# A fused lookup, product and residual kernel: first weight blocks in halves, and the third pair's input loaded ahead of the lookup table

## The chip, the cores and the metric

The kernel runs on one core of a Trainium2 chip. A core has TensorE (matrix products), VectorE, ScalarE and GpSimd (elementwise work), and SyncE, which here only issues DMAs. The engines run side by side, each through its own list of instructions in order, and wait for one another by semaphores. The metric is the device time of one execution in microseconds: the median of three runs is 536.0 us (535.99 to 536.07).

## The reference

`x` is 128 batches of 64 x 1024 in float32. Each batch picks one of 16 matrices of 64 x 64 by its index, multiplies x by it from the left, then multiplies by a 1024 x 1024 int8 weight with a scale for each column, and adds a bias and x itself:

```python
def _L0_cond_ref(x, condition, weights):
    W = weights[condition]
    return jnp.einsum('bct,bcd->bdt', x, W)

def _L0_ffn_ref(x, w_q, scale, bias):
    w = w_q.astype(jnp.float16) * scale[None, :]
    out = jnp.einsum('bsi,io->bso', x, w)
    return out + bias

x = x + _L0_ffn_ref(_L0_cond_ref(x, itok_B_0_15, L0_cond_weights), L0_ffn_w_q, L0_ffn_scale, L0_ffn_bias)
```

## The kernel before, in words

The two products are done in the other order, which gives the same result: first x by the weight, then the picked 64 x 64 matrix by that. Two batches make a pair of 128 rows, and there are 64 pairs, numbered from 0. For a pair:

- SyncE loads x as `xq` (four buffers, four DMAs of 128 KB called quarters).
- VectorE transposes it to `xt` (lines 683, 696), so that the 1024 inputs lie on partitions in 8 blocks of 128.
- ScalarE copies it to `xt_hi` in a form of 32 bits that TensorE takes in one pass (lines 484, 525), and GpSimd forms the remainder `xt_lo = xt - xt_hi` (lines 365, 421). Pair 2 has buffers of its own, borrowed from the end of the kernel: in the profile they are named `end_g`.
- TensorE does stage 2: for each block k and each half h of 512 output columns, `xt_hi` and `xt_lo` by `w`, added up in `g_ps` (lines 820, 862; later pairs 833 and 840). A pair has 2 x 8 x 2 = 32 matmuls of 128x512.
- ScalarE copies `g_ps` to `gg` (line 515), VectorE writes the remainder into the other half of the rows (line 689, `g_low`), and TensorE does stage 3 with the picked matrix `cw` (line 911). The rest adds bias and x and stores.

Weights: the int8 blocks arrive in `wq_words`. VectorE multiplies a block by the scale, spread over partitions in `o_ps`, into `w16` (line 705, `scale_w`), and ScalarE widens that into `w` (line 520, `widen`). The lookup table goes to `parts` in three copies side by side, high, low, high: GpSimd writes the two high ones (line 430), VectorE the low one (line 737), and ScalarE picks from it (line 508).

The order of each engine is written out by hand. The first pairs are the opening: TensorE runs warming matmuls on zeros (`keep_warm`, line 857) while the first data arrive, then goes through pairs 0 and 1 together, block by block. Pair 2 uses the `g_ps` buffers of pair 0, so its first matmul waits for the pieces of `gg` of the first half of pair 0, from ScalarE and VectorE (`s_ghi`, `s_glo`, both 2). Stage 3 of pair 0 stands within stage 2 of pair 2, behind `S3_LATE` blocks. VectorE's order between is: weight products and transposes of pairs 0 and 1, transpose of pair 2, low part of the table, transpose of pair 3, four `gg` pieces of pair 0.

Of the kernel before, what the change touches and what calls it, by code (L numbers as in the profile page):

```python
# [5 lines left out]
def cond_ffn_residual(  # L6
# [51 lines left out]
    DMA = 16  # L58
    WARM = (5, 11)

    PIECES = [slice(0, 2), slice(2, KT // 2), slice(KT // 2, KT)]
    THIRD = 2
    S3_LATE = 4
    WQ_BLOCKS = [(0, 2), (2, 4), (4, KT)]
    WQ_BLOCK_OF = [n for n, (lo, hi) in enumerate(WQ_BLOCKS) for _ in range(lo, hi)]
# [76 lines left out]
    with ctx:  # L142
# [6 lines left out]
        def sem(name):  # L149
            return ctx.enter_context(nc.semaphore(name))  # L150
# [53 lines left out]
        s_w16 = sem("w16_ready")  # L204
        s_w = sem("w_ready")
        s_idle = sem("idle_zeroed")
        s_thi = sem("table_high_ready")
# [57 lines left out]
        def _(sp):  # L265
# [39 lines left out]
            for g in GROUPS:  # L305
                load_half(1, g, BACK, s_xq[1])
            for b in range(BP):
                sp.dma_start(table[rows(b), :, :], cond_w).then_inc(s_table, DMA)
            sp.dma_start(cond_sb[:, :], cond.rearrange("(a b) -> a b", a=1)).then_inc(s_cond, DMA)
            load_quarters(2, 2)  # L310
            load_quarters(3, 3)
# [49 lines left out]
        def _(pool):  # L361
# [63 lines left out]
            for n in range(len(PIECES)):  # L425
                first_low(0, n)
                first_low(1, n)
            pool.wait_ge(s_table, BP * DMA)
            for at in (0, 2 * D):
                nc.gpsimd.tensor_copy(parts[:, :, at:at + D], table[:, :, :]).then_inc(s_thi, 1)  # L430
            take_low(2, THIRD)
            nc.gpsimd.memset(ones[:, :], ONE).then_inc(s_ones, 1)
            pool.wait_ge(s_bias, DMA)
# [47 lines left out]
        def _(act):  # L481
# [30 lines left out]
            def g_high(pair, two, h):  # L512
                act.wait_ge(s_g, HALVES * pair + h + 1)
                for b in range(BP):
                    nc.scalar.activation(gg[two][b][rows(b), cols(h)], g_ps[two][h][rows(b), :], ACT.Copy  # L515
                                         ).then_inc(s_ghi, 1)

            def widen(k):
                act.wait_ge(s_w16, k + 1)
                nc.scalar.activation(w[:, k, :], w16[:, k, :], ACT.Copy).then_inc(s_w, 1)  # L520
# [28 lines left out]

            widen(0)  # L550
            first_high(0, 0)
            widen(1)
            first_high(1, 0)
# [7 lines left out]
            widen(5)  # L561
            widen(6)
            widen(7)
            take_high(2, THIRD)

# [92 lines left out]
        def _(dve):  # L658
# [34 lines left out]
            def first_turn(pair, n):  # L693
# [5 lines left out]
                ).then_inc(s_xt if n == len(PIECES) - 1 else s_first[pair]["xt"], 1)  # L699

            def scale_w(k):
                if k == 0:
                    dve.wait_ge(s_scale_ps, HALVES)
                dve.wait_ge(s_wq[WQ_BLOCK_OF[k]], DMA * NQ)
                nc.vector.tensor_tensor(w16[:, k, :], wq_sb[:, k, :], o_ps[1][:, :], ALU.mult).then_inc(s_w16, 1)
# [13 lines left out]

            scale_w(0)  # L720
            first_turn(0, 0)
            scale_w(1)
            first_turn(1, 0)
# [6 lines left out]
            first_turn(1, 2)  # L730
            for k in range(5, KT):
                scale_w(k)
            dve.wait_ge(s_xtlo, 1)
            transpose(2, 2, 0, 0)
            dve.wait_ge(s_table, BP * DMA)
            dve.wait_ge(s_thi, 1)
# [80 lines left out]
        def _(pe):  # L817
# [40 lines left out]

            def first_part(pair, part, k):
                pe.wait_ge(s_w, k + 1)  # L860
                for h in range(HALVES):
                    nc.tensor.matmul(g_ps[pair][h][:, :], part[pair][:, k, :], w[:, k, cols(h)],  # L862
                                     start=(k == 0 and part is xt_hi), stop=False)
# [14 lines left out]
            def opening():  # L878
                keep_warm(WARM[0])
                spread_scale()  # L880
                keep_warm(WARM[1])

                pe.wait_ge(s_first[0]["xt_hi"], 1)
                first_part(0, xt_hi, 0)
                pe.wait_ge(s_first[0]["xt_lo"], 1)
                first_part(0, xt_lo, 0)
                first_part(0, xt_hi, 1)
                first_part(0, xt_lo, 1)
                pe.wait_ge(s_first[1]["xt_hi"], 1)
                pe.wait_ge(s_first[1]["xt_lo"], 1)  # L890
                first_blocks(1, 0)
                first_blocks(1, 1)
                for pair in range(TWO):
                    pe.wait_ge(s_first[pair]["xt_hi"], 2)
                    pe.wait_ge(s_first[pair]["xt_lo"], 2)
                    first_blocks(pair, 2)
                for pair in range(TWO):
                    first_blocks(pair, 3)
                for pair in range(TWO):
                    pe.wait_ge(s_xthi, pair + 1)  # L900
                    pe.wait_ge(s_xtlo, pair + 1)
                    first_blocks(pair, 4)
                for pair in range(TWO):
                    first_blocks(pair, 5)

                for pair in range(TWO):
                    first_blocks(pair, 6)
                    first_blocks(pair, 7)
# [27 lines left out]
            def period(pair, s, r):  # L936
# [9 lines left out]
                if isinstance(pair, int) and pair == 2:  # L946
                    pe.wait_ge(s_ghi, BP)
                    pe.wait_ge(s_glo, BP)
                    stage2(0, 0, range(S3_LATE), THIRD)
                    stage3(0, 0)  # L950
                    stage2(0, 0, range(S3_LATE, KT), THIRD)
                    stage2(0, 1, x_two=THIRD)
# [72 lines left out]
```

## Time and profile before

| | before |
|---|---|
| median of 3 runs | 536.0 us |
| the profiled execution's own time | 535.98 us |
| its span in the profile | 534.3 us |
| TensorE busy | 528.5 us, 99% |
| VectorE busy | 447.9 us, 84% |
| ScalarE busy | 455.9 us, 85% |
| GpSimd busy | 420.8 us, 79% |

Times in the profile count from the start of the span. A busy time is a sum over instructions. Matmuls overlap in the pipeline: one is listed with some 0.40 us, while the next starts 0.233 us later. An idle time stands in brackets with the event that ended it.

### The profile page before, as it was taken

To read this page: it belongs to the slowest core of one execution; us is meant where nothing else is said; L and a number is where in the kernel's file an instruction comes from. 1 tells how busy PE (TensorE), PEld (TensorE's weight loads), DVE (VectorE), ACT (ScalarE), POOL (GpSimd) and SP (SyncE) were. 2 spreads that over 40 slices of the span, in tenths; PEclk is the share of its full clock that TensorE was granted. 3 is DMA by queue.
4 is the path that set the end of the run, shared out by engine and by line. 5 is a ranking of instruction groups with operands and counts; after the bars stand their busy time and mean duration, and the time that the engine had idled before them with its cause. 6 is when DMAs were issued, how large, how long until landed. Compare 5 with 4: busy or idle time off the path is not lost.

```text
span 534.3 us, 9054 instructions
## 1 busy us (share of the span) xinstructions
PE 528.5 (99%) x2351; PEld 347.0 (65%) x2351; DVE 447.9 (84%) x555; ACT 455.9 (85%) x711; POOL 420.8 (79%) x268
## 2 busy tenths in 40 slices
PE   8999999999999999999999999999999999999997
PEld 4787666666666666666666666666666666666664
DVE  7888888888888888888888889888898888888874
ACT  6799898898888988988988988999989999898661
POOL 3548888787787887787887888899988999878783
PEclk9999999999999999999999999999999999999999
DMA  6987988877877778878779777788788797886756
GB/s 183 246 186 197 219 183 197 198 178 210 207 180 201 180 183 226 180 192 200 173 200 224 170 195 189 182 215 186 184 206 215 197 202 187 213 204 147 191 118 237
DMA packets 58764, 103.94 MB, mean 195 GB/s; under 512 B 6609, under 2 KB 41682, under 8 KB 58738
## 3 DMA queue, kind: packets, MB, share of 16 engines
q1 hardware_dynamic: 49058, 71.13, 42.5%
q0 software_dynamic: 8640, 31.46, 35.2%
q10 hardware_dynamic: 1040, 1.05, 0.6%
q8 instruction: 11, 0.18, 0.2%
q14 instruction: 15, 0.12, 0.1%
HBM read 69.01 MB, written 34.60 MB: 194 GB/s over the span
## 4 chain that ended last, share of the span: by engine, by line
PE 97%; ACTq 1%; ACT 1%; DVE 0%; issue 0%; DVEq 0%; POOL 0%; POOLq 0%
PE g_ps L833 40%; PE g_ps L840 38%; PE o_ps L911 11%; PE g_ps L820 8%; PE g_ps L931 0%; ACTq L543 0%; ACTq L537 0%; PE g_ps L862 0%; DVE gg L689 0%; ACT L548 0%; ACT w L520 0%; POOL xt_lo L421 0%; DVEq L142 0%; ACT gg L515 0%; ACT xt_hi L525 0%
## 5 line engine op out<-in xcount | busy, mean ns | idle before, releaser
L833 PE MATMUL g_ps<-w,xt_hi 128*128 128x512 f32 x928 | 245.5, 407 | 0.0
L840 PE MATMUL g_ps<-w,lo 128*128 128x512 f16 x928 | 211.1, 380 | 0.0
L689 DVE TENSOR_TENSOR gg<-g_ps,gg 64x512 fp32r<-64x512 f32 x248 | 170.8, 689 | 43.3 <-ACT gg L515 36.9
L833 PEld LDWEIGHTS g_ps<-w,xt_hi 128*128 128x128 f32 x928 | 174.6, 188 | 44.1
L515 ACT ACTIVATE gg<-g_ps 64x512 fp32r<-64x512 f32 x248 | 146.0, 589 | 51.8 <-PE g_ps L833 44.4
L380 POOL TENSOR_TENSOR res<-res,bias_bc 128x1024 f32<-128x1024 f32 x60 | 129.5, 2159 | 62.0 <-DVE res L717 61.7
L840 PEld LDWEIGHTS g_ps<-w,lo 128*128 128x128 f16 x928 | 84.1, 98 | 108.7 <-issue 16.0
L717 DVE TENSOR_TENSOR res<-o_ps,low 64x1024 f32<-64x1024 f32 x120 | 146.7, 1222 | 5.0 <-ACT low L532 1.4
L371 POOL TENSOR_TENSOR lo<-xt,xt_hi 128x1024 f16<-128x1024 f32 x58 | 146.0, 2517 | 2.1 <-ACT xt_hi L484 1.8
L532 ACT ACTIVATE low<-o_ps 64x1024 f32<-64x1024 f32 x124 | 125.2, 1010 | 6.1 <-PE o_ps L911 4.6
L683 DVE STREAM_TRANSPOSE xt<-xq 128x1024 f32<-128x1024 f32 x62 | 77.2, 1245 | 24.2 <-POOL xq L387 22.0
L387 POOL TENSOR_SCALAR xq<-xq,factor 128x1024 f32<-128x1024 f32 x58 | 73.4, 1265 | 2.3 <-DVE factor L675 2.3
L384 POOL DMA_DIRECT2D res<-in_x_dram x60 | 52.2, 869 | 19.2 <-DVE factor L675 18.3
L911 PE MATMUL o_ps<-gg,cw 128*128 128x512 f32 x248 | 67.2, 393 | 0.1
L484 ACT ACTIVATE xt_hi<-xt 128x1024 fp32r<-128x1024 f32 x61 | 64.8, 1062 | 1.5
L503 ACT ACTIVATE size<-xq 128x1024 bf16<-128x1024 f32 x58 | 61.3, 1057 | 1.3
L911 PEld LDWEIGHTS o_ps<-gg,cw 128*128 128x128 f32 x248 | 46.4, 188 | 11.4 <-issue 0.7
L494 ACT ACTIVATE cw<-parts,inverse 128x128 fp32r x112 | 38.8, 393 | 1.3
L820 PE MATMUL g_ps<-w,xt_hi 128*128 128x512 f32 x76 | 30.2, 398 | 0.0
L820 PE MATMUL g_ps<-w,xt_lo 128*128 128x512 f32 x76 | 30.1, 396 | 0.0
L673 DVE TENSOR_SCALAR inverse<-clamped 128x2 int32<-128x2 int32 x29 | 17.9, 618 | 1.0
L820 PEld LDWEIGHTS g_ps<-w,xt_hi 128*128 128x128 f32 x76 | 14.3, 188 | 3.4
(55 smaller groups left out, 171.1 us busy)
## 6 DMA issues: line engine op xcount, KB each, us to landing
out_dram<-res SPq DMA_DIRECT2D x61, 512.0 KB, 3.2
xq<-in_x_dram SPq DMA_DIRECT2D x240, 128.0 KB, 4.0
res<-in_x_dram POOLq DMA_DIRECT2D x60, 512.0 KB, 5.6
wq_words<-in_x_dram SPq DMA_DIRECT2D x2, 512.0 KB, 6.5
xq<-out_dram SPq DMA_DIRECT2D x8, 128.0 KB, 3.6
res<-in_x_dram SPq DMA_DIRECT2D x2, 512.0 KB, 5.3
xq<-in_x_dram SPq DMA_DIRECT2D x12, 64.0 KB, 2.3
out_dram<-wq_words SPq DMA_DIRECT2D x3, 256.0 KB, 3.8
```

The lines of the kernel that those rows point to most:

```text
L371: nc.gpsimd.tensor_tensor(lo16[two][:, :, :], xt[two][:, :, :], xt_hi[two][:, :, :].bitcast(fp32), ALU.subtract).then_inc(s_xtlo, 1)
L380: nc.gpsimd.tensor_tensor(res[t][:, :], res[t][:, :], bias_bc[:, :], ALU.add).then_inc(s_biased, 1)
L387: nc.gpsimd.tensor_scalar(xq[s][:, :, :], xq[s][:, :, :], factor[:, s:s + 1], 1.0, ALU.mult, ALU.mult).then_inc(s_xs, 1)
L515: nc.scalar.activation(gg[two][b][rows(b), cols(h)], g_ps[two][h][rows(b), :], ACT.Copy).then_inc(s_ghi, 1)
L532: nc.scalar.activation(low[rows(b), :], o_ps[b][rows(1 - b), :], ACT.Copy).then_inc(s_low, 1)
L683: nc.vector.transpose(xt[two][:, :, :].rearrange("p j (q c) -> p q j c", c=Q), xq[s][:, :, :].rearrange("p q (j t) -> p q j t", t=Q)).then ...
L689: nc.vector.tensor_tensor(gg[two][b][rows(1 - b), cols(h)], g_ps[two][h][rows(b), :], gg[two][b][rows(b), cols(h)].bitcast(fp32), ALU.subtract
L717: nc.vector.tensor_tensor(total[rows(b), :], o_ps[b][rows(b), :], low[rows(b), :], ALU.add).then_inc(s_both, 1)
L820: last = nc.tensor.matmul(g_ps[two][h][:, :], part[two if x_two is None else x_two][:, k, :], w[:, k, cols(h)], start=(k == 0 and part is ...
L833: last = nc.tensor.matmul(g_ps[two][h][:, :], xt_hi[two][:, k, :], w[:, k, cols(h)], start=(first and k == 0), stop=(not first and k == KT ...
L840: last = nc.tensor.matmul(g_ps[two][h][:, :], lo16[two][:, k, :], w16[:, k, cols(h)], start=(first and k == 0), stop=(not first and k == K ...
L911: return nc.tensor.matmul(o_ps[b][:, cols(h)], cw[two][b][:, :], gg[two][b][:, cols(h)], start=True, stop=True)
```

## The change

Weight blocks 0 and 1 are multiplied and widened in halves of 512 columns, with semaphores of their own for the first halves (`scale_first`, `widen_first`). TensorE's first matmuls wait for halves, its order in the opening changes a little, and it does 9 instead of 11 warming matmuls before them. The load of pair 2 is issued before that of the table. Pair 2 is transposed ahead of the product of block 7 on VectorE and copied ahead of the widening of block 7 on ScalarE. On GpSimd both table copies stand behind the remainder of pair 2. Stage 3 of pair 0 stands behind six instead of four blocks of pair 2.

```diff
-    WARM = (5, 11)
+    WARM = (5, 9)
+    FIRST_S3_LATE = 6
@@ SyncE
+            load_quarters(2, 2)
             for b in range(BP):
                 sp.dma_start(table[rows(b), :, :], cond_w).then_inc(s_table, DMA)
             sp.dma_start(cond_sb[:, :], cond.rearrange("(a b) -> a b", a=1)).then_inc(s_cond, DMA)
-            load_quarters(2, 2)
@@ GpSimd
-            pool.wait_ge(s_table, BP * DMA)
-            for at in (0, 2 * D):
+            def table_high(at):
+                pool.wait_ge(s_table, BP * DMA)
                 nc.gpsimd.tensor_copy(parts[:, :, at:at + D], table[:, :, :]).then_inc(s_thi, 1)
+
             take_low(2, THIRD)
+            table_high(0)
+            table_high(2 * D)
@@ ScalarE
+            def widen_first(k, h):
+                act.wait_ge(s_w16_first if h == 0 else s_w16, k + 1)
+                nc.scalar.activation(w[:, k, cols(h)], w16[:, k, cols(h)], ACT.Copy
+                                     ).then_inc(s_w_first if h == 0 else s_w, 1)
...
-            widen(0)
+            widen_first(0, 0)
             first_high(0, 0)
-            widen(1)
+            widen_first(0, 1)
+            widen_first(1, 0)
+            widen_first(1, 1)
             first_high(1, 0)
...
             widen(6)
+            take_high(2, THIRD)
             widen(7)
-            take_high(2, THIRD)
@@ VectorE
+            def scale_first(k, h):
+                dve.wait_ge(s_scale_ps, h + 1)
+                dve.wait_ge(s_wq[WQ_BLOCK_OF[k]], DMA * NQ)
+                nc.vector.tensor_tensor(w16[:, k, cols(h)], wq_sb[:, k, cols(h)], o_ps[1][:, cols(h)], ALU.mult
+                                        ).then_inc(s_w16_first if h == 0 else s_w16, 1)
...
-            scale_w(0)
+            scale_first(0, 0)
             first_turn(0, 0)
-            scale_w(1)
+            scale_first(0, 1)
+            scale_first(1, 0)
+            scale_first(1, 1)
...
-            for k in range(5, KT):
-                scale_w(k)
+            scale_w(5)
+            scale_w(6)
             dve.wait_ge(s_xtlo, 1)
             transpose(2, 2, 0, 0)
+            scale_w(7)
             dve.wait_ge(s_table, BP * DMA)
             dve.wait_ge(s_thi, 1)
@@ TensorE
-                first_part(0, xt_hi, 1)
-                first_part(0, xt_lo, 1)
+                for h in range(HALVES):
+                    first_part(0, xt_hi, 1, [h])
+                    first_part(0, xt_lo, 1, [h])
                 pe.wait_ge(s_first[1]["xt_hi"], 1)
+                first_part(1, xt_hi, 0)
+                first_part(1, xt_hi, 1)
                 pe.wait_ge(s_first[1]["xt_lo"], 1)
-                first_blocks(1, 0)
-                first_blocks(1, 1)
+                first_part(1, xt_lo, 0)
+                first_part(1, xt_lo, 1)
...
-                for pair in range(TWO):
-                    pe.wait_ge(s_xthi, pair + 1)
-                    pe.wait_ge(s_xtlo, pair + 1)
-                    first_blocks(pair, 4)
-                for pair in range(TWO):
-                    first_blocks(pair, 5)
+                pe.wait_ge(s_xthi, 1)
+                pe.wait_ge(s_xtlo, 1)
+                first_blocks(0, 4)
+                pe.wait_ge(s_xthi, 2)
+                first_part(1, xt_hi, 4)
+                first_blocks(0, 5)
+                pe.wait_ge(s_xtlo, 2)
+                first_part(1, xt_lo, 4)
+                first_blocks(1, 5)
...
-                    stage2(0, 0, range(S3_LATE), THIRD)
+                    stage2(0, 0, range(FIRST_S3_LATE), THIRD)
                     stage3(0, 0)
-                    stage2(0, 0, range(S3_LATE, KT), THIRD)
+                    stage2(0, 0, range(FIRST_S3_LATE, KT), THIRD)
```

The places in each engine's order on which the times of the change depend follow. On ScalarE, at the start of the opening, the kernel before has (w16 is a weight block before widening, xt0 and xt1 are the transposed pairs 0 and 1):

```order
L548 ACT_TABLE_LOAD
L548 ACTIVATE table_load<-idle 128x1
L520 ACTIVATE w<-w16 128x1024
L525 ACTIVATE xt_hi0<-xt0 128x256
L520 ACTIVATE w<-w16 128x1024
L525 ACTIVATE xt_hi1<-xt1 128x256
```

The changed kernel has at the same place:

```order
L559 ACT_TABLE_LOAD
L559 ACTIVATE table_load<-idle 128x1
L526 ACTIVATE w<-w16 128x512
L536 ACTIVATE xt_hi0<-xt0 128x256
L526 ACTIVATE w<-w16 128x512 x3
L536 ACTIVATE xt_hi1<-xt1 128x256
```

Half a block stands ahead of the first piece of pair 0, and three halves instead of one whole block ahead of that of pair 1. On GpSimd, at the end of the opening, the kernel before has (xt_lo1 from xt1 in 128x512 is the last piece of pair 1, end_g1 the remainder of pair 2):

```order
L421 TENSOR_TENSOR xt_lo0<-xt0,xt_hi0 128x512
L421 TENSOR_TENSOR xt_lo1<-xt1,xt_hi1 128x512
L430 CAST parts<-table 128x16x64 x2
L365 TENSOR_TENSOR end_g1<-xt0,end_g0 128x1024
L432 MEMSET ones 128x128
```

The changed kernel has:

```order
L424 TENSOR_TENSOR xt_lo0<-xt0,xt_hi0 128x512
L424 TENSOR_TENSOR xt_lo1<-xt1,xt_hi1 128x512
L368 TENSOR_TENSOR end_g1<-xt0,end_g0 128x1024
L433 CAST parts<-table 128x16x64 x2
L438 MEMSET ones 128x128
```

The two copies of the table moved behind the remainder of pair 2. On VectorE, from the last products of the opening to the first gg pieces, the kernel before has (xt0 from xq2 is the transpose of pair 2, xt1 from xq3 that of pair 3):

```order
L705 TENSOR_TENSOR w16<-wq_words,o_ps1 128x1024 x3
L683 STREAM_TRANSPOSE xt0<-xq2 128x4x8x32
L737 TENSOR_TENSOR parts<-table,parts 128x16x64
L683 STREAM_TRANSPOSE xt1<-xq3 128x4x8x32
L689 TENSOR_TENSOR gg0_0<-g_ps0_0,gg0_0 64x512
L689 TENSOR_TENSOR gg0_1<-g_ps0_0,gg0_1 64x512
```

The changed kernel has:

```order
L722 TENSOR_TENSOR w16<-wq_words,o_ps1 128x1024 x2
L696 STREAM_TRANSPOSE xt0<-xq2 128x4x8x32
L722 TENSOR_TENSOR w16<-wq_words,o_ps1 128x1024
L757 TENSOR_TENSOR parts<-table,parts 128x16x64
L696 STREAM_TRANSPOSE xt1<-xq3 128x4x8x32
L702 TENSOR_TENSOR gg0_0<-g_ps0_0,gg0_0 64x512
L702 TENSOR_TENSOR gg0_1<-g_ps0_0,gg0_1 64x512
```

One product moved behind the transpose of pair 2. The low part of the table, which waits for GpSimd's first copy, stands ahead of the transpose of pair 3 and the gg pieces in both.

## Rows read from the trace of the kernel before

**Rows 1.** The page: busy time and share of each engine, and the chain by engine.

```profile
PE 528.5 (99%) x2351; PEld 347.0 (65%) x2351; DVE 447.9 (84%) x555; ACT 455.9 (85%) x711; POOL 420.8 (79%) x268
...
PE 97%; ACTq 1%; ACT 1%; DVE 0%; issue 0%; DVEq 0%; POOL 0%; POOLq 0%
```

**Rows 2.** Timeline of TensorE: start, length, line, operation, count, idle before and its end.

```profile
4.30 2.92 PE L857 MATMUL o_ps<-idle 128*128 128x512 f16 x11
7.52 0.73 PE L862 MATMUL g_ps<-w,xt_hi 128*128 128x512 f32 x2 [0.30 <-ACT xt_hi L525]
8.41 0.73 PE L862 MATMUL g_ps<-w,xt_lo 128*128 128x512 f32 x2 [0.16 <-POOL xt_lo L421]
...
23.48 2.11 PE L820 MATMUL g_ps<-w,end_g 128*128 128x512 f32 x8 [0.35 <-DVE gg L689]
```

**Rows 3.** Timeline of TensorE's weight loads, one per matmul, in the warming.

```profile
1.74 0.15 PEld L857 LDWEIGHTS o_ps<-idle 128*128 128x128 f16 x1 [0.27 <-issue]
2.16 0.15 PEld L857 LDWEIGHTS o_ps<-idle 128*128 128x128 f16 x1 [0.28 <-issue]
...
5.11 1.61 PEld L857 LDWEIGHTS o_ps<-idle 128*128 128x128 f16 x8 [0.24 <-issue]
```

**Rows 4.** Timeline of ScalarE, opening and the start of pair 2.

```profile
6.12 1.04 ACT L520 ACTIVATE w<-w 128x1024 fp32r<-128x1024 f16 x1
7.07 0.40 ACT L525 ACTIVATE xt_hi<-xt 128x256 fp32r<-128x256 f32 x1
7.37 1.04 ACT L520 ACTIVATE w<-w 128x1024 fp32r<-128x1024 f16 x1
...
11.55 0.61 ACT L525 ACTIVATE xt_hi<-xt 128x512 fp32r<-128x512 f32 x1
...
19.07 1.06 ACT L484 ACTIVATE end_g<-xt 128x1024 fp32r<-128x1024 f32 x1 [1.38 <-DVE xt L683]
21.30 2.44 ACT L515 ACTIVATE gg<-g_ps 64x512 fp32r<-64x512 f32 x4 [1.17 <-PE g_ps L820]
```

**Rows 5.** Timeline of VectorE, opening and the start of pair 2.

```profile
4.63 1.22 DVE L705 TENSOR_TENSOR w<-wq_words,o_ps 128x1024 f16<-128x1024 int8 x1 [1.63 <-DMA wq_words<-in_L_ffn_w_q_dram]
5.77 0.44 DVE L696 STREAM_TRANSPOSE xt<-xq 128x256 f32<-128x256 f32 x1
...
12.52 0.71 DVE L696 STREAM_TRANSPOSE xt<-xq 128x512 f32<-128x512 f32 x1 [0.24 <-DMA xq<-in_x_dram]
13.15 3.45 DVE L705 TENSOR_TENSOR w<-wq_words,o_ps 128x1024 f16<-128x1024 int8 x3
17.79 1.25 DVE L683 STREAM_TRANSPOSE xt<-xq 128x1024 f32<-128x1024 f32 x1 [1.19 <-DMA xq<-in_x_dram]
18.96 1.18 DVE L737 TENSOR_TENSOR parts<-table,parts 128x1024 fp32r<-128x1024 f32 x1
20.06 1.24 DVE L683 STREAM_TRANSPOSE xt<-xq 128x1024 f32<-128x1024 f32 x1
21.93 2.85 DVE L689 TENSOR_TENSOR gg<-g_ps,gg 64x512 fp32r<-64x512 f32 x4 [0.62 <-ACT gg L515]
```

**Rows 6.** Timeline of GpSimd, the end of the opening.

```profile
15.62 2.03 POOL L430 CAST parts<-table 128x1024 fp32r<-128x1024 f32 x2 [0.28 <-DMA table<-in_L_cond_weights_dram]
20.28 2.40 POOL L365 TENSOR_TENSOR end_g<-xt,end_g 128x1024 fp32r<-128x1024 f32 x1 [2.62 <-ACT end_g L484]
22.62 0.21 POOL L432 MEMSET ones<- 128x128 bf16 x1
```

**Rows 7.** Timeline of SyncE's DMA issues: the table, then the loads of pairs 2 and 3.

```profile
10.82 1.19 SPq L308 DMA_DIRECT2D table<-in_L_cond_weights_dram x2
...
12.58 3.64 SPq L271 DMA_DIRECT2D xq<-in_x_dram x8
```

**Rows 8.** Landing times, 8 to 18 us: first line 271's, then line 287's.

```profile
DMA to landing us min/median/max: 3.5/4.0/4.6
DMA to landing us min/median/max: 2.0/2.1/2.2
```

More of the change, by code:

```diff
@@ L205, in cond_ffn_residual @@
         s_w = sem("w_ready")
+        s_w16_first = sem("w16_first_half_ready")
+        s_w_first = sem("w_first_half_ready")
         s_idle = sem("idle_zeroed")
@@ L699, in first_turn @@
                 ).then_inc(s_xt if n == len(PIECES) - 1 else s_first[pair]["xt"], 1)
+            def scale_first(k, h):
[3 more added lines that the diff above has]
+                                        ).then_inc(s_w16_first if h == 0 else s_w16, 1)
             def scale_w(k):
-                if k == 0:
-                    dve.wait_ge(s_scale_ps, HALVES)
                 dve.wait_ge(s_wq[WQ_BLOCK_OF[k]], DMA * NQ)
@@ L857, in keep_warm, with first_part @@
                     nc.tensor.matmul(o_ps[0][:, cols(0)], idle[:, 0:P], idle[:, :], start=True, stop=True)
-            def first_part(pair, part, k):
-                pe.wait_ge(s_w, k + 1)
-                for h in range(HALVES):
+            def first_part(pair, part, k, halves=range(HALVES)):
+                for h in halves:
+                    if k < TWO and h == 0:
+                        pe.wait_ge(s_w_first, k + 1)
+                    else:
+                        pe.wait_ge(s_w, k + 1)
                     nc.tensor.matmul(g_ps[pair][h][:, :], part[pair][:, k, :], w[:, k, cols(h)],
```

## The prediction, written before the changed kernel ran

> **What bounds the kernel now.** I read the page's busy shares first, then the chain that ended last, then TensorE's timeline with its idle times, and last the timelines of the four engines that feed it in the first 26 us. The page shows TensorE busy for 528.5 of 534.3 us, and 97% of the chain is TensorE [rows 1]. So the time is one long row of matmuls, and a change can only move its start, the idle gaps in it, or the matmuls themselves. The matmuls are the same in number apart from two warming ones, and the change is confined to the opening, so the question is when TensorE starts real work and when it passes from the opening (pairs 0 and 1) to pair 2. The timeline of TensorE gives three idle times to look at [rows 2]: 0.30 us before the first real matmul at 7.52, which ends with ScalarE's xt_hi; 0.16 us at 8.41, which ends with GpSimd's xt_lo; and 0.35 us at 23.48, where pair 2 begins, which ends with VectorE's gg (line 689). Nothing behind 23.48 is a wait for an event fixed in time: what the other engines do there follows from TensorE's own results, so a shift at 23.48 is carried to the end.
>
> **The opening, worked out: 0.43 us earlier.** ScalarE is bound by its own table load until 6.12, when the first widening begins; the next instruction starts 0.95 later, at 7.07, and the one after it 0.30 later, at 7.37 [rows 4]. VectorE's first product starts at 4.63 and its transpose at 5.77 [rows 5]; with half the columns the transpose starts near 5.2 and is done before 5.7, so VectorE does not hold ScalarE's xt_hi. The halved widening is not in the trace. Half of the 0.95 pitch is 0.48 and is the lower end; the 128x512 copy of ScalarE at 11.55 took 0.61, and less the 0.09 by which the next one starts before the modelled end it is 0.52. I take 0.52, the nearer row. xt_hi of pair 0 then starts at 6.64 instead of 7.07, 0.43 earlier (0.47 at the lower end), the first matmul comes at 7.09, and GpSimd's xt_lo, which follows it, lets TensorE go on at 8.41 - 0.43 = 7.98. The second matmul of pair 0 waits for the second half of block 0, which ScalarE ends near 6.94 + 0.61 = 7.55; that lies inside the wait for xt_lo and costs nothing. Two fewer warming matmuls of about 0.21 [rows 3] end the warming at 6.79, again 0.30 ahead of the first real one, so they neither delay nor help. ScalarE has three halves where one whole block stood: xt_hi of pair 1 starts at 6.94 + 3 x 0.52 = 8.50, 0.18 later than 7.37 + 0.95 = 8.32. VectorE has 0.24 of idle at 12.52 [rows 5] that swallows its own extra starts (0.1 to 0.2 us). TensorE reads pair 1 only after six more matmuls from 7.98, near 9.5, with xt_hi done at 8.9. Its new order (both high blocks of pair 1 before the low ones, the last piece of pair 1 split) asks for xt_lo later and changes no number of matmuls: value nothing, a gain of 0.1 at most. Blocks 5 and 6 are untouched. If the change ended here, everything would be 0.43 us earlier.
>
> **Pair 2 and the table, worked out: pair 2 begins later.** This is the term that decides. In the kernel before, VectorE gets to the gg pieces in this order: transpose of pair 2 at 17.79, low part of the table at 18.96, transpose of pair 3 at 20.06, and gg at 21.93 after 0.62 of idle [rows 5]. GpSimd made both table copies at 15.62 to 17.65, in a hole ahead of xt_lo of pair 2 (named end_g) at 20.28 [rows 6]. So the copy that VectorE's table instruction waits for was ready long before it was asked for. In the new order of GpSimd xt_lo of pair 2 stands first, and VectorE's table instruction and the transpose of pair 3 and the gg pieces stand behind the copy that follows it. The new chain runs over four engines, and its start is the transpose of pair 2 at a time T.
>
> T: VectorE has products 5 and 6 from 13.15, at a pitch of (3.45 - 1.18)/2 = 1.135, and is free at 15.42 [rows 5]; that is the lower end. The load of pair 2 is issued from 10.82 instead of 12.58 [rows 7]. In the kernel before, it let the transpose go at 17.79, so a load moved by 1.76 lets it go at 16.03. But it now has the table's place in the queue, 512 KB in place of 512 KB, and the table had landed at 15.62. The slowest of these loads took 4.6 us to land [rows 8], which from the fourth issue at 10.82 + 3 x 0.46 = 12.20 is 16.8, the upper end. I take 15.6, by the table's landing, which is the nearest row.
>
> From T on: transpose to start of ScalarE's copy 19.07 - 17.79 = 1.28; that copy to start of xt_lo 20.28 - 19.07 = 1.21; xt_lo to GpSimd's next instruction 22.62 - 20.28 = 2.34; the first copy of the table, half of 2.03 and some, 1.05, and 0.10 to hand over (0.03 from VectorE to ScalarE and 0.15 from ScalarE to GpSimd in these rows); the low part of the table to the next 20.06 - 18.96 = 1.10; the transpose of pair 3 1.25; first gg piece to TensorE's restart 23.48 - 21.93 = 1.55. The sum is 9.88, and 15.6 + 9.88 = 25.48. TensorE had restarted at 23.48, so it is 2.00 us late. Its own last matmul of the opening ends at 23.13 - 0.43 = 22.70, so the idle time of 0.35 becomes 2.8. The gain of the opening is swallowed by it, since the restart does not depend on it.
>
> Other edits of this part. Product 7 stands behind the transpose: it ends near 15.6 + 1.25 + 1.18 = 18.0 and its widening near 19.05; TensorE wants block 7 of pair 0 twelve matmuls of 0.24 [rows 2] before the end of the opening, near 19.8. It is 0.7 in time; if T is at its upper end it is 0.4 late, which then lies in front of the long wait and costs nothing. The table now lands where pair 2 did, near 17.8, while GpSimd asks at 20.4: nothing. The first gg copy of ScalarE (21.30 before [rows 4]) comes 0.4 earlier and is no longer what VectorE waits for. Stage 3 of pair 0 after twelve instead of eight matmuls (0.244 each in [rows 2]) is asked at 25.48 + 2.9 = 28.4, and the four gg pieces (2.85 [rows 5]) are there at 26.8, before which the cw pieces are picked: no wait, and with eight there would have been none either. Behind it VectorE keeps its order. It and TensorE are both 2.0 late, so the distances between them, and those of GpSimd, which waits for both, stay as they were.
>
> **Sum.** The profiled run took 535.98 us, which is the median 536.0 shown. 535.98 + 2.00 = 537.98. With T between 15.42 and 16.03 it is 537.8 to 538.4, and with the slowest landing 539.2. The opening adds nothing to it.
>
> **Rivals.**
> *The clock falls in the new gap.* The 128x512 warming matmuls at 1.33 to 5.1 stand 0.43 apart, and from 5.11 on 0.21 apart [rows 3]: TensorE ran at the lower of its levels (1.2 GHz) after standing idle, and at 2.4 GHz after some work. The kernel before has no gap over 0.35 us after that, so it can't show what 2.8 us does. If the array falls back there, it runs at half pace for as long as at the start, 5.11 - 1.33 = 3.8 us, and loses 1.9: 537.98 + 1.9 = 539.9. For it: the gap is the longest of the run. Against it: the 0.35 gap and the 0.30 one left the pitch at 0.21 to 0.24. The Trainium skill, "TensorE: Matmul & The Clock Gate", section "Part 1: The HAM clock gate", says that the array's default is the half rate and that an array left idle is put back to it. By that rule taken by itself the sum would be 539.9; no row here shows a gap of this length, so I leave it a rival.
>
> *Faster: the chain is not in the way.* If GpSimd came to the table copy by 18.0, VectorE would be at gg at 21.5, TensorE would restart 0.43 earlier with its 0.35 gap, and the time would be 535.98 - 0.43 = 535.5. It decides from a copy of the table before xt_lo of pair 2. The order of the new GpSimd has xt_lo first, and this could only come from xt_lo taking no time; every one in the trace takes 2.4 [rows 6]. The smaller form, an xt_lo that runs quicker while VectorE is idle, would have to give 1 us back to bring the time within 537.0.
>
> *Late landing.* The four quarters of pair 2 land at 16.8, as the slowest did: restart at 26.7, 539.2. For it: the loads of pair 1 are under way at the same time. Against it: the first of these were there after 2.0 to 2.2 us [rows 8].
>
> *No gain at the front.* The half widening might bring nothing. That costs 0.43 in the opening and is covered by the wait at pair 2: still 538.0. So it is no rival for the time, only for its explanation.
>
> **Chances.** The forecast 0.78 (its own range 537.6 to 538.5); the clock 0.09, late landing 0.04, faster 0.05, and a chain quick enough for no difference 0.04. A measurement of this kernel can tell about 0.2%, 1.07 us, so up to 537.07 is the same. Slower is 0.78 + 0.09 + 0.04 = 0.91; same 0.04; faster 0.05. The range is 537.3 to 539.3: it leaves out the clock's full price (0.09) and the two quicker cases (0.09), and takes in the late landing and a part of a clock loss.
>
> **What would show it.** TensorE's first g_ps matmul near 7.1 and the one after xt_lo near 8.0; its idle before the first matmul of pair 2 between 2.6 and 3.2 us and put down to VectorE's gg; the transpose of pair 2 near 15.6, the table copies on GpSimd from 20.4 instead of 15.6, VectorE's table instruction near 21.5 after some 3 us of idle, gg from 23.9; no new idle times after it. The forecast is wrong if the table copies start before xt_lo of pair 2, if VectorE's table instruction waits for less than a microsecond, or if matmuls behind the gap stand 0.43 apart.

## The result: slower, by more than three times the forecast

| | before | after |
|---|---|---|
| median of 5 runs | 535.99 us (535.94 to 536.07) | 542.43 us (541.18 to 542.69) |
| ratio, 95% interval | | 1.0113 (1.0102 to 1.0124) |
| profiled execution's own time | 535.98 us | 541.31 us |
| its span | 534.3 us | 539.6 us |
| TensorE busy | 528.5 us, 99% | 530.1 us, 98% |

The forecast was 538.0 us with a range up to 539.3. The direction came out as forecast and the size did not: the kernel lost 6.4 us where 2.0 were expected. The runs of after also lie further apart (1.5 us) than those of before (0.13 us): two at 541.2 to 541.3 with a mean granted clock of 0.996, three at 542.4 to 542.7 with 0.993 or 0.994. The profiled run is one of the two quicker. The clock itself will turn out to be one of the causes.

The waits of TensorE over the whole changed kernel are now two large ones beside the start (engine and tile, what it waited for, us in total, times, longest):

```profile
PE g_ps L840 <- DVE gg L702: 3.6, 1, 3.6
PE o_ps L877 <- DVE idle L672: 1.3, 1, 1.3
PE o_ps L940 <- ACT gg L521: 1.0, 1, 1.0
```

Its timeline in after shows where they stand (start, length, engine, line, operation, count, idle before). This answers to [rows 2]:

```profile
7.10 1.02 PE L885 MATMUL g_ps<-w,xt_hi 128*128 128x512 f32 x2
7.99 0.73 PE L885 MATMUL g_ps<-w,xt_lo 128*128 128x512 f32 x2
...
26.35 4.58 PE L840 MATMUL g_ps<-w,end_g 128*128 128x512 f32 x12 [3.63 <-DVE gg L702]
30.76 1.09 PE L940 MATMUL o_ps<-gg,cw 128*128 128x512 f32 x4
...
36.36 0.40 PE L840 MATMUL g_ps<-w,xt_hi 128*128 128x512 f32 x1
...
50.70 1.16 PE L940 MATMUL o_ps<-gg,cw 128*128 128x512 f32 x4 [1.01 <-ACT gg L521]
51.70 0.40 PE L840 MATMUL g_ps<-w,xt_hi 128*128 128x512 f32 x1
```

Set beside the same instructions of before, these starts show the delay growing in three steps. Pair 2 began at 23.48 [rows 2] and begins at 26.35: 2.87 late. In the kernel before the first matmul of pair 3 and the one behind stage 3 of pair 3 stood here:

```profile
31.95 0.40 PE L820 MATMUL g_ps<-w,xt_hi 128*128 128x512 f32 x1
...
46.34 0.40 PE L820 MATMUL g_ps<-w,xt_hi 128*128 128x512 f32 x1
```

So pair 3 is 36.36 - 31.95 = 4.41 late, another 1.54 that is no wait but slow matmuls: twelve of pair 2 took 4.58 us. At 51.70 the delay is 51.70 - 46.34 = 5.36, another 0.95, which is the wait ahead of 50.70. From there on nothing is added: the spans differ by 539.6 - 534.3 = 5.3. The three terms are 2.87, 1.54 and 0.95. The row at 50.70 names ScalarE's gg, but ScalarE had done its pieces of that half by 48.86; VectorE's ended at 50.60, and it is these that TensorE waited for:

```profile
47.65 1.21 ACT L521 ACTIVATE gg<-g_ps 64x512 fp32r<-64x512 f32 x2
...
49.19 1.41 DVE L702 TENSOR_TENSOR gg<-g_ps,gg 64x512 fp32r<-64x512 f32 x2
```

The feeding engines show the first term. GpSimd and then VectorE in after, to be read beside [rows 6] and [rows 5]:

```profile
18.15 2.40 POOL L368 TENSOR_TENSOR end_g<-xt,end_g 128x1024 fp32r<-128x1024 f32 x1 [2.62 <-ACT end_g L490]
20.49 2.04 POOL L433 CAST parts<-table 128x1024 fp32r<-128x1024 f32 x2
...
15.67 1.25 DVE L696 STREAM_TRANSPOSE xt<-xq 128x1024 f32<-128x1024 f32 x1 [0.22 <-DMA xq<-in_x_dram]
16.84 1.18 DVE L722 TENSOR_TENSOR w<-wq_words,o_ps 128x1024 f16<-128x1024 int8 x1
21.64 1.96 DVE L757 TENSOR_TENSOR parts<-table,parts 128x1024 fp32r<-128x1024 f32 x1 [3.62 <-POOL parts L433]
23.53 1.23 DVE L696 STREAM_TRANSPOSE xt<-xq 128x1024 f32<-128x1024 f32 x1
24.79 2.85 DVE L702 TENSOR_TENSOR gg<-g_ps,gg 64x512 fp32r<-64x512 f32 x4
```

The copies stand behind the remainder of pair 2, VectorE waits 3.62 us for the first, and then its table instruction takes 1.96 us, where it took 1.18 in [rows 5]. GpSimd's second copy runs until 22.53, beside it.

The granted clock by stretches (stretch, length, TensorE busy and matmuls, clock, DMA share, GB/s) shows the second term:

```profile
22.00:26.00 4.00, 0.71 (x4) 1.00 1.05 234
26.00:29.00 3.00, 2.65 (x7) 0.58 0.57 177
29.00:30.00 1.00, 1.00 (x4) 0.54 0.00 0
30.00:40.00 10.00, 10.00 (x44) 1.00 0.61 167
```

1.00 is 2.4 GHz and 0.50 is 1.2 GHz; 0.58 and 0.54 are means over stretches that hold both. After 3.63 us in which it stood idle, TensorE ran pair 2 at the lower level to almost 30.

For the opening this column shows nothing: it prints 1.00 from 1 to 4 us too, where the warming matmuls stand 0.43 apart, as those of pair 2 do up to 29.76. There the lower level is read from that distance alone.

### The profile page after: what moved, and what is told of

It reads as the page before. It is cut to its first block, busy times and chain, and to the rows that moved or that the text cites. A ratio compares the mean times of both kernels' runs of the same rounds, so it can differ in the third digit from the quotient of the medians.

```text
span 539.6 us, 9059 instructions
## 1 busy us (share of the span) xinstructions
PE 530.1 (98%) x2349; PEld 348.2 (65%) x2349; DVE 449.0 (83%) x557; ACT 456.6 (85%) x713; POOL 421.3 (78%) x268
## 3 DMA queue, kind: packets, MB, share of 16 engines
q10 hardware_dynamic: 1040, 1.05, 0.6%
## 4 chain that ended last, share of the span: by engine, by line
PE 92%; SPq 2%; ACT 1%; issue 1%; DVE 1%; POOL 1%; DMA 1%; ACTq 1%; DVEq 0%; POOLq 0%
PE g_ps L853 40%; PE g_ps L860 37%; PE o_ps L940 10%; PE g_ps L840 4%; SPq L290 1%; SPq L287 1%; DMA xq<-in_x_dram 1%; ACTq L493 0%; ACT gg L521 0%; DVE xt L696 0%; POOL end_g L368 0%; PE g_ps L960 0%; ACT low L543 0%; DVE gg L702 0%; SPq L274 0%
## 5 line engine op out<-in xcount | busy, mean ns | idle before, releaser
L840 PE MATMUL g_ps<-w,xt_lo 128*128 128x512 f32 x70 | 27.7, 395 | 0.0
```

The lines of the kernel that those rows point to most:

```text
L840: last = nc.tensor.matmul(g_ps[two][h][:, :], part[two if x_two is None else x_two][:, k, :], w[:, k, cols(h)], start=(k == 0 and part is ...
```

## Experiments

The theory after reading both traces: the late table copy costs 2.0, GpSimd's second copy beside VectorE's instruction 0.8, the clock 1.5 or more, and the wait at 50.7 about 1. Its rivals: that part of the loss lies in the halves, the load order or ScalarE's order; that the matmuls of pair 2 are slow for their data; that VectorE's instruction is slow for the place of its data. The kernels were timed in three sets, each with the kernel before in it, which took 535.95 us every time. One run of each kernel has a trace.

### Both table copies first again (copies_first)

```diff
-            take_low(2, THIRD)
             table_high(0)
             table_high(2 * D)
+            take_low(2, THIRD)
```

> The changed kernel with GpSimd's two table copies ahead of the remainder of pair 2 (xt_lo into end_g), all else as changed. Theory (the loss is the late first table copy and what follows from the long idle time of TensorE): copies at 17.8 to 19.9, VectorE's table instruction near 18.9 (1.2 to 2.0 long), transpose of pair 3 to 22.0, pair 2 starts on TensorE at 23.1 to 23.6 with under 1 us of idle, the clock stays at 2.4 GHz, time 535.6 to 536.2. Rival (halves, load order or the ScalarE order are to blame for part of it): 537 or more.

Measured: 536.11 us (535.73 to 536.28, 10 runs), ratio 1.0002 (0.9992 to 1.0012). One line moved on GpSimd takes the whole loss away, to within 0.2 us. The halves, the load order and ScalarE's order cost nothing net. They don't show their gain either: pair 2 started at 23.76, a little behind what was expected, since the table now lands later and VectorE's instruction was slow here too. TensorE, GpSimd and VectorE in copies_first:

```profile
23.76 3.04 PE L840 MATMUL g_ps<-w,end_g 128*128 128x512 f32 x12 [1.00 <-DVE gg L702]
...
17.93 2.02 POOL L433 CAST parts<-table 128x1024 fp32r<-128x1024 f32 x2 [1.76 <-DMA table<-in_L_cond_weights_dram]
19.91 3.36 POOL L368 TENSOR_TENSOR end_g<-xt,end_g 128x1024 fp32r<-128x1024 f32 x1
...
19.07 1.96 DVE L757 TENSOR_TENSOR parts<-table,parts 128x1024 fp32r<-128x1024 f32 x1 [0.51 <-POOL parts L433]
```

VectorE's 1.96 lies beside the second copy, and then GpSimd's remainder takes 3.36 instead of 2.40, beside the rest of VectorE's instruction. Each is held up by the other.

### One copy first, one behind (one_copy_first)

```diff
-            take_low(2, THIRD)
             table_high(0)
+            take_low(2, THIRD)
             table_high(2 * D)
```

> The changed kernel with GpSimd's first table copy ahead of the remainder of pair 2 and the second behind it. Theory: VectorE's table instruction near 18.9, transpose of pair 3 done by 22, pair 2 starts on TensorE at 23.1 to 23.5, time 535.5 to 536.0. Rival (something else in the change costs part of the 6 us): 537 or more.

Measured: 537.97 us (537.36 to 540.25, 7 runs), ratio 1.0046 (1.0029 to 1.0063). The expectation missed, and the time alone would have spoken for the rival. The trace says otherwise:

```profile
19.11 2.39 POOL L368 TENSOR_TENSOR end_g<-xt,end_g 128x1024 fp32r<-128x1024 f32 x1
21.45 2.03 POOL L433 CAST parts<-table 128x1024 fp32r<-128x1024 f32 x1
...
19.25 3.34 DVE L757 TENSOR_TENSOR parts<-table,parts 128x1024 fp32r<-128x1024 f32 x1 [1.08 <-POOL parts L433]
...
25.33 4.58 PE L840 MATMUL g_ps<-w,end_g 128*128 128x512 f32 x12 [2.62 <-DVE gg L702]
```

VectorE's table instruction started beside the remainder and took 3.34 us: it ended 1.1 us after GpSimd's 21.50, which is about its length alone (1.18 in [rows 5]), so it waited for GpSimd to end. The copy behind took 2.03 in place of 1.05. So the size of the hold depends on what GpSimd started just before. Four of the seven runs, all with a mean clock of 1.00, lie at 537.4 to 538.0, and three with 0.996 or 0.997 at 540.0 to 540.3: the same kernel loses some 2.5 us more when the clock falls.

### The second copy kept away (second_copy_waits)

```diff
             table_high(0)
+            pool.wait_ge(s_tlo, 1)
             table_high(2 * D)
```

> The changed kernel; GpSimd's second table copy also waits until VectorE has written the low part, so the two never run side by side. Theory (VectorE's table instruction took 1.96 instead of 1.18 us because GpSimd's second copy ran beside it): it takes 1.18 here, pair 2 starts near 25.55 instead of 26.35. If the clock then stays up and the slow index loads of ScalarE are not hit, the time is 538.0 to 538.3, which is the prediction on record; if the clock still falls in the idle time of 2.9, 539.3 to 541. Rival (the instruction is slow for the place of its data): 1.96 again and 541 to 542.7.

Measured: 540.46 us (538.18 to 541.05, 4 runs), ratio 1.0088 (1.0071 to 1.0105). VectorE and TensorE in the profiled run, which took 538.18:

```profile
21.74 1.23 DVE L758 TENSOR_TENSOR parts<-table,parts 128x1024 fp32r<-128x1024 f32 x1 [3.62 <-POOL parts L433]
...
25.71 3.04 PE L841 MATMUL g_ps<-w,end_g 128*128 128x512 f32 x12 [2.86 <-DVE gg L703]
```

The instruction takes 1.23 us on the same data once GpSimd is idle, so the rival on its data falls. In this run the clock stayed at 1.00, and the time is the one on record. In the other three it was 0.997 and they took 540.4 to 541.1. Only the first has a trace, so the idle time of the other three isn't known; it is the same kernel, and the clock fell in three runs and not in the fourth.

### The gap filled (gap_filled)

```diff
+                if isinstance(pair, int) and pair == 2:
+                    keep_warm(14)
                 pe.wait_ge(s_xthi, pair + 1)
                 pe.wait_ge(s_xtlo, pair + 1)
```

> The changed kernel with 14 matmuls on zeros (3.0 us) put in front of the waits of pair 2, where TensorE stands idle; they write a bank of o_ps that is free there. Theory (the long idle time makes the clock fall to 1.2 GHz and that costs 1.5 to 2.8 us): pair 2 starts at 26.35 as before, granted clock 1.00 all through, the runs agree within 0.3 us, time 539.8, or 538.9 if the slow index loads of ScalarE are not hit. Rival (the slow matmuls after the gap come from their data or the memory, not from the idle time): the first twelve matmuls of pair 2 again take 4.6 us and the time stays at 541 to 542.7.

Measured: 539.06 us (538.78 to 539.18, 4 runs), ratio 1.0056 (1.0040 to 1.0073). TensorE, and its clock by stretches:

```profile
22.55 3.20 PE L877 MATMUL o_ps<-idle 128*128 128x512 f16 x14
26.64 3.05 PE L840 MATMUL g_ps<-w,end_g 128*128 128x512 f32 x12 [0.90 <-DVE gg L702]
...
26.00:29.00 3.00, 2.35 (x10) 1.00 0.69 184
```

Fourteen more matmuls make the kernel 3.4 us faster than after. The same twelve matmuls, on the same data and after an even later start (26.64, where 26.35 was expected), take 3.05 instead of 4.58 us, so their slowness came from the idle time. The runs agree within 0.4 us again. The wait at stage 3 of pair 3 is gone too, which makes it a consequence of the slow stretch and not a term of its own.

### That wait by itself (numbers_early)

ScalarE reads the two table indices of a pair into registers before it picks. In after the two reads for pair 3 were slow. Here are those of after, then the same two of before (min, median and max in ns, first and last start):

```profile
L493 ACTq TENSOR_LOAD <-cond_sb x2: 944/992/1040, 39.3 to 40.6; - x2
```

```profile
L487 ACTq TENSOR_LOAD <-cond_sb x2: 272/275/278, 34.9 to 35.5; - x2
```

```diff
             pick(2, 0, table_numbers(2))
+            numbers_three = table_numbers(3)
...
+                if isinstance(pair, int) and pair == 3:
+                    numbers = numbers_three
-                if not (isinstance(pair, int) and pair in ENDS):
+                elif not (isinstance(pair, int) and pair in ENDS):
                     numbers = table_numbers(pair)
```

> The changed kernel; ScalarE reads the two table indices of pair 3 right behind those of pair 2, before it takes down stage 3 of pair 1, instead of behind that. Theory (two index loads of 1.04 and 0.94 us, in the time of GpSimd's adding DMA, made ScalarE 0.95 late, and that came out as the wait of 1.01 at 50.7): no wait there, 0.9 to 1.0 less in runs with the same clock: 540.3 to 541.8, median near 541.5. Rival (the wait at 50.7 comes from VectorE or from the transfers being late): the wait of about 1 us stays and the time is 541.2 to 542.7.

Measured: 541.26 us (540.69 to 542.23, 4 runs), ratio 1.0105 (1.0088 to 1.0122). One of the four, at 542.23, lies above what was expected. The profile has no idle time of TensorE behind 26.67, though the clock fell as in after:

```profile
26.67 4.59 PE L843 MATMUL g_ps<-w,end_g 128*128 128x512 f32 x12 [3.97 <-DVE gg L705]
...
28.00:30.00 2.00, 2.00 (x6) 0.50 0.25 76
```

From the start of pair 2 to the end it takes 539.0 - 26.67 = 512.3 us, against 539.6 - 26.35 = 513.3 in after: 0.9 less. So the slow reads were what made ScalarE late, and this the 0.95.

Why they were slow isn't settled, but the traces show when. GpSimd issues a DMA that adds x to the result, for 60 of the 64 pairs. In after the two reads began 1.8 and 3.1 us behind such an issue, at 37.58; in before 0.6 and 1.2 us behind it, and took 0.28. In numbers_early they stand ahead of the issue and took 0.28 as well. In the whole trace of before, all 28 reads that began 1.25 to 3.5 us behind one took over 0.4 us, and 3 of the other 100 did. Over all thirteen traces it is 385 of 389, and 36 of the other 1275. With the clock up in gap_filled, the first of the two took 0.27 and the second 0.63, without a wait of TensorE: the slow stretch moved both further into that time. No run changed the transfer alone.

### The order of GpSimd alone, in the kernel before (pool_order_only)

```diff
+            take_low(2, THIRD)
             pool.wait_ge(s_table, BP * DMA)
             for at in (0, 2 * D):
                 nc.gpsimd.tensor_copy(parts[:, :, at:at + D], table[:, :, :]).then_inc(s_thi, 1)
-            take_low(2, THIRD)
```

> The kernel before with one edit: GpSimd's two table copies behind the remainder of pair 2. Theory: the same chain from the later transpose at 17.79: remainder 20.28 to 22.62, first copy to 23.7, VectorE's table instruction 1.96 long beside the second copy, transpose of pair 3 to 26.9, pair 2 starts at 28.3 to 28.5, 4.9 late, after 5.3 of idle; the clock falls in every run (1.5 to 2.8) and the wait behind it (about 1) may come: 542.4 to 544.7, so this edit alone is worse than the whole change. Rival (the loss needs the new load order or the halves): under 541.

Measured: 543.53 us (542.76 to 543.60, 4 runs), ratio 1.0137 (1.0120 to 1.0154). Pair 2 starts at 28.49:

```profile
28.49 3.75 PE L820 MATMUL g_ps<-w,end_g 128*128 128x512 f32 x8 [5.36 <-DVE gg L689]
...
33.64 5.77 PE L820 MATMUL g_ps<-w,end_g 128*128 128x512 f32 x24
...
30.00:32.00 2.00, 2.00 (x6) 0.50 0.15 40
32.00:34.00 2.00, 2.00 (x7) 0.62 0.37 110
```

This edit alone costs 5.0 us of start, and more than the whole change. The earlier load and transpose of pair 2 give 28.49 - 26.35 = 2.1 of it back. The profiled run has a mean clock of 0.994, and in it the lower level lasts longer than in after. The twelve matmuls ahead of 33.64 took 33.64 - 28.49 = 5.15 us, where before needs 26.35 - 23.48 = 2.87:

```profile
26.35 5.76 PE L820 MATMUL g_ps<-w,end_g 128*128 128x512 f32 x24
```

So this fall of the clock cost 5.15 - 2.87 = 2.28, against 1.54 in after's trace.

### The opening alone (opening_only, opening_only_again, opening_warm11)

opening_only takes the changed kernel and puts everything around pair 2 back:

```diff
-            load_quarters(2, 2)
             for b in range(BP):
                 sp.dma_start(table[rows(b), :, :], cond_w).then_inc(s_table, DMA)
             sp.dma_start(cond_sb[:, :], cond.rearrange("(a b) -> a b", a=1)).then_inc(s_cond, DMA)
+            load_quarters(2, 2)
...
-            take_low(2, THIRD)
             table_high(0)
             table_high(2 * D)
+            take_low(2, THIRD)
...
-            take_high(2, THIRD)
             widen(7)
+            take_high(2, THIRD)
...
+            scale_w(7)
             dve.wait_ge(s_xtlo, 1)
             transpose(2, 2, 0, 0)
-            scale_w(7)
...
-    FIRST_S3_LATE = 6
+    FIRST_S3_LATE = 4
```

> The changed kernel with load order, GpSimd's, VectorE's and ScalarE's order around pair 2 and stage 3's place as in the kernel before: what is left are the halves of blocks 0 and 1, nine warming matmuls and TensorE's new order in the opening. Theory: first matmul near 7.1, the opening ends 0.43 earlier, pair 2 starts near 23.05: 535.5 to 535.6. Rival (what VectorE has ahead of gg leaves no room): 535.9 to 536.1.

Measured: 535.54 us (535.49 to 535.70, 10 runs), ratio 0.9992 (0.9983 to 1.0002). Pair 2 starts 0.39 earlier than in [rows 2]:

```profile
23.09 2.10 PE L840 MATMUL g_ps<-w,end_g 128*128 128x512 f32 x8 [0.40 <-DVE gg L702]
```

> The same kernel as opening_only, in more rounds: 535.5 to 535.6, 0.4 below the kernel before in every run. If the 0.4 seen first was chance, the runs overlap those of before.

Measured again: 535.54 us (535.50 to 535.55, 11 runs) against 535.95 (535.90 to 536.11, 21 runs), ratio 0.9992 (0.9983 to 1.0001). The interval just takes in 1, but in neither set do the runs of the two kernels overlap. It is 0.4 us ahead of the kernel before. opening_warm11 is the same with `WARM = (5, 11)`:

> opening_only with eleven warming matmuls again. Theory (the first real matmul would then start near 7.25 instead of 7.1, but xt_lo at 7.98 is what TensorE waits for next): the same 535.5 to 535.6. Rival (the second real matmul, which waits for the second half of block 0, pushes xt_lo's matmuls back): 535.7 to 535.9.

Measured: 535.53 us (535.49 to 536.00, 11 runs), ratio 0.9994 (0.9985 to 1.0003). The medians are equal, and in both traces the first product stands at 7.10 (7.25 was expected with eleven) and the next at 7.98. But three of the eleven runs with eleven warming matmuls lie at 535.78 to 536.00, and none of the 21 with nine above 535.70, so a cost in some runs isn't ruled out.

### The table instruction behind the first gg pieces (table_low_later)

```diff
-            dve.wait_ge(s_table, BP * DMA)
-            dve.wait_ge(s_thi, 1)
-            nc.vector.tensor_tensor(parts[:, :, D:2 * D], table[:, :, :], parts[:, :, 0:D].bitcast(fp32),
-                                    ALU.subtract).then_inc(s_tlo, 1)
             dve.wait_ge(s_xtlo, 2)
             transpose(3, 3, 0, 1)
...
-            for h in range(HALVES):
-                g_low(0, 0, h)
+            g_low(0, 0, 0)
+            dve.wait_ge(s_table, BP * DMA)
+            dve.wait_ge(s_thi, 1)
+            nc.vector.tensor_tensor(parts[:, :, D:2 * D], table[:, :, :], parts[:, :, 0:D].bitcast(fp32),
+                                    ALU.subtract).then_inc(s_tlo, 1)
+            g_low(0, 0, 1)
```

> The changed kernel with one edit on VectorE: transpose of pair 3, then the two gg pieces of the first half of pair 0, then the low part of the table, then the other gg pieces. GpSimd keeps its new order. Theory: the two gg pieces wait only for ScalarE (21.5), pair 2 starts on TensorE near 23.05 with 0.3 of idle, the table instruction stands near 23.0, alone, 1.2 long, gg is complete at 25.5 and stage 3 of pair 0 is asked at 26.0: 535.5 to 535.7, faster than both kernels. Rival (cw for stage 3 comes too late, since ScalarE picks only behind the table): a second idle time of 0.5 to 1 at stage 3, 536 to 536.5.

Measured: 537.68 us (537.61 to 537.77, 6 runs), ratio 1.0032 (1.0020 to 1.0045). Neither expected time came, 535.5 to 535.7 or the rival's 536 to 536.5. Pair 2 starts early, as expected; what follows was not expected:

```profile
23.14 3.05 PE L840 MATMUL g_ps<-w,end_g 128*128 128x512 f32 x12 [0.35 <-DVE gg L702]
26.40 1.16 PE L940 MATMUL o_ps<-gg,cw 128*128 128x512 f32 x4 [0.21 <-ACT cw L514]
...
39.99 1.16 PE L940 MATMUL o_ps<-gg,cw 128*128 128x512 f32 x4 [1.23 <-DVE res L734]
...
25.75 0.51 ACT L514 ACTIVATE cw<-parts 128x128 fp32r x2 [2.35 <-issue]
```

Pair 2 starts at 23.14 and its idle time of 3.63 is gone with GpSimd's order left as changed. So it was VectorE's table instruction, and what stands behind it, that held TensorE. But ScalarE picks only at 25.75, 2 us later than before, and everything in its row behind that is late; its copy `low` starts at 36.24 instead of 34.48, VectorE's `res` behind it at 37.36 instead of 35.61, and TensorE waits 1.23 for that at 39.99. A wait taken off one engine's row had been moved to another's.

### Both missing terms taken away (two_removed)

second_copy_waits with `keep_warm(10)` in front of pair 2, as in gap_filled.

> The changed kernel with both of the terms taken away that the prediction lacked: GpSimd's second table copy waits for VectorE's low part, and ten matmuls on zeros (2.1 us) stand where TensorE is idle. If these two, with the index loads that follow from the second, are all that stood between the prediction and the result, pair 2 starts at 25.5 to 25.8, the clock stays up, every run agrees within 0.4 us and the time is the one on record, 538.0 (537.8 to 538.3). If something else is missing, it is 539 or more, or the runs still fall into two groups.

Measured: 538.12 us (538.03 to 538.36, 5 runs), ratio 1.0040 (1.0027 to 1.0054). Pair 2 starts at 25.92, and the clock is 1.00 in all five runs:

```profile
25.92 3.05 PE L841 MATMUL g_ps<-w,end_g 128*128 128x512 f32 x12 [1.02 <-DVE gg L703]
```

With the hold between GpSimd and VectorE and the fall of the clock removed, the changed kernel takes the time on record within 0.2 us, though the late first copy is still there. Pair 2 starts 0.1 behind the expected 25.5 to 25.8, as its transpose began at 16.01. These two terms, and what they brought with them, are the whole of the miss, as far as the runs can tell.

## Why the prediction was wrong, by its own steps

- **The opening.** Forecast: first matmul at 7.09, the next after xt_lo at 7.98. Measured 7.10 and 7.99. opening_only shows it worth 0.4 where nothing behind it is late, and the changed kernel lost it in the wait at pair 2, as written. The end of the warming at 6.79 did not come. Its matmuls stood 0.43 apart up to 6.00, and in before only up to 5.11, so nine of them ran on to the first real one. In second_copy_waits the same nine pushed that one to 7.58. It cost nothing there, as pair 2 waits for something else. The warming in after:

```profile
4.29 2.97 PE L877 MATMUL o_ps<-idle 128*128 128x512 f16 x9
```

- **T.** Forecast 15.6, measured 15.67; the load did take the table's place in the queue. Remainder at 18.15, first copy at 20.49, VectorE's instruction at 21.64, against 18.09, 20.43 and 21.58: each within 0.1. The 15.6 had some luck: in the seven other traces with the load moved forward the transpose began at 15.79 to 16.22. With 16.01 in two_removed the recorded chain gives 25.89 for pair 2, and it was 25.92.
- **The step that failed first** is the term "the low part of the table to the next 20.06 - 18.96 = 1.10". It measured 23.53 - 21.64 = 1.89. The row it was read from had GpSimd idle beside it; in the new order a table copy of GpSimd stood beside it by necessity, as the second follows the first on whose end VectorE starts. The prediction moved an instruction next to another engine's without asking what the two do to each other. That is 0.8 of the miss. The Trainium skill, "SBUF — State Buffer", section "SBUF: two separate sides", says that VectorE with two inputs in SBUF, the on-chip memory, and GpSimd when it reads SBUF need the same pair of ports, that whoever starts first has them for its whole instruction, and that the other waits. The traces agree: 1.96 beside a copy (after), 3.34 beside the remainder (one_copy_first), 3.36 instead of 2.40 the other way round (copies_first), and 1.23 alone (second_copy_waits).
- **The second** is the rival on the clock, which got a chance of 0.09. The gap came out as 3.6 us rather than 2.8, and the clock fell in all five runs. Its price of 1.9 was near: 1.54 in this trace, 2.28 in that of pool_order_only. What was misjudged is the chance. The argument against it rested on gaps of 0.30 and 0.35 us, some ten times shorter. Even the gap that was forecast would have been in danger: the kernel whose trace has a gap of 2.86 lost its clock in three of four runs, the one with 2.62 in three of seven, and the one with 1.00 in none of ten.
- **The third** is the sentence that the distances between the engines behind pair 2 "stay as they were". They did while the clock stayed up, in gap_filled and two_removed. After the slow stretch ScalarE's index reads took 1.98 together instead of 0.55 (0.90 in gap_filled), and VectorE's gg pieces of pair 3, which in before ended at 45.24 with TensorE asking at 45.28, had no slack for it: 0.95.
- **The sum.** Profiled run: 535.98 + 2.87 + 1.54 + 0.95 = 541.34, measured 541.31. Without 0.8, the clock and the reads it is 538.1. The median is 1.1 above this run, with a lower mean clock in the three longest runs; the 2.28 of pool_order_only, which has nearly the same mean clock, would cover 0.7 of that, and the rest isn't shown. The mechanism on record, a chain over four engines from the late copy, stands; it was mis-sized by 0.8 at one link, and the range did not reach to what its own gap would set off.
- **The rival on the faster side** was right to name the copy ahead of the remainder as the point that decides, and wrong about what it would bring: copies_first came out at 536.1 and not at 535.5, since the table lands later and the hold is paid there too.

## What to carry to other kernels

When a change makes one engine start on another's result, look at what that other engine does next, as the two will run side by side: durations read from rows where the neighbour was idle don't hold then. When a kernel bound by TensorE gets an idle time of microseconds, price the gap twice, for itself and for the clock after it, and give the second a real chance; filling it with idle matmuls is a cheap test, and here it gave back 3.4 of 6.4 us. And a table or side computation is best moved by asking who stands behind it in each engine's row, not only who reads it.

## What the runs showed of the hardware that was not expected

- VectorE's table instruction (two inputs in on-chip memory, 128x1024) took 1.18 to 1.23 us alone, 1.96 beside a copy of GpSimd and 3.34 beside GpSimd's subtraction. The `gg` pieces, which read one input from `g_ps`, kept their 2.85 us for four in [rows 5] and in after, with a remainder of GpSimd beside part of them.
- The fall of the clock isn't the same from run to run. one_copy_first, with an idle time of 2.62 us in its trace, has runs at 537.4 and at 540.3. The Trainium skill, "TensorE: Matmul & The Clock Gate", section "Part 1: The HAM clock gate", says that the half rate is the default and that an idle array goes back to it; the clock by stretches above (0.54 to 0.58 after the gap, 1.00 once it had been filled) agrees.
- An index read by ScalarE into a register took 0.27 us as a rule and up to 1.25 in the kernel before. The long reads are those that begin 1.25 to 3.5 us behind the issue of GpSimd's adding DMA (28 of 28 in before, 385 of 389 over all traces). Two of them in a place without slack cost 0.95.
